# Sixteen tile numbers in one register load: how VectorE and TensorE learn where a chunk of edges belongs

## The chip, the cores and the metric

The kernel runs on one core of one Trainium2 chip. The metric is the device time of one execution in microseconds (us), as the median of several runs. The profile is of one more execution, recorded by the hardware profiler.

Beside each engine that computes stands a sequencer, the part that reads the program: it works out addresses in registers, waits for semaphores, and hands the instructions over to its engine. The trace shows a sequencer's own instructions under names with a q (DVEq for VectorE's, PEldq for TensorE's).

## The reference: four graph layers with sums over edges

A graph of 3125 nodes with 256 features and 50000 edges, sorted by target, goes through four residual layers. What matters here is the sum over edges that all of them hold:

```python
def _L0_gnn_ref(x, edge_row, edge_col, adj_val, weight, bias):
    support = x @ weight
    msgs = adj_val[:, None] * support[edge_col]
    output = jax.ops.segment_sum(msgs, edge_row, num_segments=x.shape[0])
    return output + bias
...
def _L3_gnn_ref(feature, src, dst, W_s, W_t, W_attn, W_fc, b_fc):
    proj_s = feature @ W_s.T
    proj_t = feature @ W_t.T
    z = proj_s[src] + proj_t[dst]
    z = jnp.where(z >= 0, z, NEG_SLOPE * z)
    e = (z @ W_attn.T)[:, 0]
    m = jax.ops.segment_max(e, src, num_segments=n)
    ...
    msg = feature[src] * alpha[:, None]
    agg = jax.ops.segment_sum(msg, dst, num_segments=n)
    return agg @ W_fc.T + b_fc
```

Layer 1 sums twice (256 and 512 wide), layer 2 twice, layer 3 makes attention scores for the edges and then a weighted sum.

## The kernel before: passes over 416 chunks of edges

The nodes lie in 25 tiles of 125 (TILES). The edges are dealt into 416 chunks (CHUNKS) of up to 128, so that all edges of a chunk have their node in the same tile. Which tile that is, is found on the chip, and written as 416 whole numbers to partition 0 of `dst_tile_i` (chunks by target) and `src_tile_i` (by source).

Seven passes go over the 416 chunks, one after the other. In each, GpSimd gathers the 128 rows of a chunk with one indirect DMA (`gathers`, L898) into one of 16 buffers in G. Four chunks' row numbers at a time are copied to `stage` first, by ScalarE (L870) or, in the last pass, by VectorE (L878), once the chunks that used those buffers are summed.

- **Passes 1 to 5** are `sum_over_edges`. VectorE builds a 0/1 (or weighted) selector of the chunk's 128 edges by the tile's 125 nodes (L910, L912), four chunks ahead. TensorE multiplies it with the gathered rows into one of four PSUM banks (L961). VectorE adds the bank to the rows of the tile in `x` or `acc` (L995, L997): `add`, which asks `tile_of` for the tile's number first. In passes 1 and 2 other work runs beside it (`aside`): L1225, L1233, L1251 and L1215 bring edge data into the chunks' order.
- **Pass 6** makes the attention scores. For each chunk TensorE spreads the own tile's projections over the edges (`expand`, L1509), for which TensorE asks `tile_of`, adds the gathered rows (L1512), and turns selectors (`turn`, L1494) and score grids (`turn_grid`, L1579).
- **Pass 7** makes the scores again, weighs, and sums: TensorE asks `tile_of` for `expand` (L1509), turns (L1494) and multiplies (L1765). VectorE scores (L1519, L1528), and adds a chunk five behind (`add`, L1814), for which it asks `tile_of` too.

`run_steps` writes a pass as 26 iterations of 16 chunks (GROUP): the first and the last written out, those between in a loop on each engine, closed by the branch at L89 (with `aside`) or L100.

`tile_of` (L917) loads one number from SBUF into a register of the asking engine (TENSOR_LOAD), and tests it against 0 and 24 (FUSED_REGOPS and SEQ_ASSERT). In the loops an ALU_OP or a short FUSED_REGOPS works out the address ahead of it.

Of the kernel before, what the change touches and what calls it, by code (L numbers as in the profile page):

```python
# [37 lines left out]
TILES = NODES // P  # L38
COLS = EDGES // P
SLOTS = 128  # L40
GROUP = 16
# [92 lines left out]
def col(buf, i, n=1, parts=P):  # L134

    if isinstance(i, int):
        return buf[0:parts, i:i + n]
    return buf[0:parts, bass.ds(i, n)]

def gnn(nc, x_in, src_in, dst_in, ew_in, L0_W, L0_b, g1, be1, g2, be2, Wm1, bm1, W1, b1, W2, b2, Wm2, bm2,
        Ws, bs, L2_W1, L2_b1, L2_W2, L2_b2, L3_Ws, L3_Wt, L3_wa, L3_Wfc, L3_bfc, out):
    ctx = ExitStack()
    with ctx:
# [761 lines left out]
        def build_selector(dve, local, weight, it, r):  # L906

            c = it * GROUP + r
            if weight is None:
# [2 lines left out]
            return nc.vector.tensor_scalar(sel[:, r % NSEL, :], iota_n[:, 0:P], col(local, c, 1, 128),  # L912
                                           col(weight, c, 1, 128), ALU.is_equal, ALU.mult)

        def tile_of(eng, tile_i, it, r):

            return eng.value_load(col(tile_i, it * GROUP + r, 1, 1), min_val=0, max_val=TILES - 1)  # L917

        bias_spread, bias_added = sem("bias_spread"), sem("bias_added")
        spreads = [0]  # L920
# [15 lines left out]
        def sum_over_edges(table, width, weight=None, by_source=False, biases=(), dest=None, aside=(), prelude=None,  # L936
# [11 lines left out]
            with nc.Block() as block:  # L948
# [33 lines left out]
                @block.vector  # L982
                def _(dve):
                    def build(it, r):
                        wait_if(dve, summed, it * GROUP + (before + r + 1 - NSEL))
                        build_selector(dve, local, weight, it, r).then_inc(built, 1)

                    def add(it, r):
                        tile = tile_of(dve, tile_i, it, r)
                        dve.wait_ge(summed, it * GROUP + (before + r + 1))  # L990
                        wait_if(dve, added, it * GROUP + (before + r))
                        row = at(acc if dest is None else dest, tile, 0, width)
                        summed_in = bank[r % NPS][0:P, 0:width]
                        if scale is None:
                            nc.vector.tensor_tensor(row, summed_in, row, ALU.add).then_inc(added, 1)  # L995
                        else:
                            nc.vector.scalar_tensor_tensor(row, summed_in, col(scale, tile), row, ALU.mult, ALU.add)\  # L997
                                .then_inc(added, 1)

                    def step(it, r):  # L1000
                        if valid(it, r + 4):
                            build(it, r + 4)
                        if valid(it, r):
                            add(it, r)
                    if prelude is not None:
                        prelude[0](dve)
                    if biases:
                        add_biases(dve, 7)
                    run_steps(dve, 4, 0, step, beside(dve, aside, 1))
                    if epilogue is not None:  # L1010
                        epilogue(dve)
# [547 lines left out]
        with nc.Block() as block:  # L1559
# [12 lines left out]
            @block.tensor  # L1572
            def _(pe):
                def turn_grid(it, r):
                    q, k = r // QUAD % 2, r % QUAD
                    pe.wait_ge(gridded, it * GROUP + (r + 1))
                    if k == 0:
                        wait_if(pe, g_summed, it * GROUP + (r - QUAD))
                    nc.tensor.transpose(bank[6 + q][0:P, k * SLOTS:(k + 1) * SLOTS], grid[r % NPS], ident[:, :])\  # L1579
                        .then_inc(g_turned, 1)  # L1580

                def step(it, r):
                    if valid(it, r + 1):
                        expand(pe, acc, tile_of(pe, src_tile_i, it, r + 1), it, r + 1, uses1, 0, WPT, True)
                    if valid(it, r + 3):
                        turn(pe, it, r + 3, 0)
                    if valid(it, r - 4):
                        turn_grid(it, r - 4)
                pe.wait_ge(rows_built, 4)
                for k, row in enumerate((chunk_row, last_row)):  # L1590
                    for j in range(PARTS):
                        last = nc.tensor.transpose(bank[7][0:PART, (PARTS * k + j) * TILES:(PARTS * k + j + 1) * TILES],
                                                   row[:, j * PART:(j + 1) * PART], ident[0:TILES, 0:TILES])
                last.then_inc(rows_turned, 1)
                pe.wait_ge(rows_built, 5)
                run_steps(pe, 3, 4, step)
# [158 lines left out]
        with nc.Block() as block:  # L1755
# [4 lines left out]
            @block.tensor  # L1760
            def _(pe):
                def multiply(it, r):
                    pe.wait_ge(weighed, it * GROUP + (r + 1))
                    wait_if(pe, added, it * GROUP + (before + r - 1))
                    nc.tensor.matmul(bank[6 + r % 2][0:P, 0:D], own_sel[r % GROUP],  # L1765
                                     gathered(WSRC, r, WPT, WPT + D), start=True, stop=True).then_inc(summed, 1)

                def step(it, r):
                    if valid(it, r + 1):
                        expand(pe, hbuf, tile_of(pe, dst_tile_i, it, r + 1), it, r + 1, uses2, CHUNKS, WSRC, r % 2 == 0)  # L1770
                    if valid(it, r + 3):
                        turn(pe, it, r + 3, CHUNKS)
                    if valid(it, r - 4):
                        multiply(it, r - 4)
                spread_biases(pe, (bfc_r[0:1, :],), 7)
                pe.wait_ge(bias_added, spreads[0])
                run_steps(pe, 3, 4, step)
# [92 lines left out]
```

## Time and profile before

| | |
|---|---|
| median of 3 runs | 4968.95 us (4966.28 to 4973.63) |
| the profiled execution's own time | 4972.78 us |
| its span in the trace | 4971.1 us |
| busy: TensorE matmul, VectorE, ScalarE, GpSimd | 86%, 66%, 32%, 63% of the span |
| seven passes, first to last gather | 509.4 to 1056.6, 1133.1 to 1692.1, 1796.5 to 2315.9, 2560.5 to 3079.5, 3123.2 to 3649.8, 3734.9 to 4268.9, 4338.5 to 4925.4 us |

The passes take some 3.9 ms of the span. An engine's share of busy time says nothing of its sequencer: register instructions, loads into registers and waits are not counted as busy.

### The profile page before, as it was taken

The page shows a single profiled execution, that of the slowest core. Times are in us where ns is not written, and L with a number is a line of the kernel's source. Part 1 is how long each engine was busy: PE and PEld are TensorE (multiplying, and loading weights), DVE is VectorE, ACT ScalarE, POOL GpSimd, SP SyncE. Part 2 cuts the span into 40 slices and gives each one's busy share as a digit, 9 for nine tenths or more (in the row PEclk, how much of TensorE's full clock was granted, in tenths as well). Part 3 has the DMA queues.
Part 4 walks back from the last instruction along what each step waited for, and adds up shares of the span by engine and source line. Part 5 has one row for each costly group of instructions (what it writes and reads, how often), then busy time and mean ns, then how long its engine had stood idle before and what let it go on. Part 6 is the DMA issues. An engine that isn't in the chain of part 4 may idle for free. (4 is left out here: it accounts for less than half of the span.)

```text
span 4971.1 us, 95013 instructions
## 1 busy us (share of the span) xinstructions
PE 4298.2 (86%) x14285; PEld 2478.9 (50%) x14286; DVE 3290.7 (66%) x9215; ACT 1575.1 (32%) x5824; POOL 3115.2 (63%) x3148
## 2 busy tenths in 40 slices
PE   2999899948999988888978898788988999799996
PEld 1666455525555422222453334333347777577775
DVE  5676889977888657775345555655545666477775
ACT  5533222232222210000230001000026777566665
POOL 2884677736777447774037775677727777366664
PEclk9999999979999999999985556665579999899998
DMA  2100333323333257774023333333324333266665
GB/s 80 28 2 8 90 98 99 99 69 100 98 96 95 79 147 210 210 209 139 0 67 105 104 105 96 99 104 105 105 65 124 102 104 103 81 185 187 186 187 149
DMA packets 212831, 536.40 MB, mean 108 GB/s; under 512 B 57350, under 2 KB 88288, under 8 KB 212759
## 3 DMA queue, kind: packets, MB, share of 16 engines
q0 software_dynamic: 173600, 492.91, 35.8%
q1 hardware_dynamic: 35338, 41.28, 2.6%
q10 hardware_dynamic: 3820, 1.43, 0.1%
q8 instruction: 23, 0.38, 0.0%
q14 instruction: 50, 0.40, 0.0%
HBM read 501.79 MB, written 33.38 MB: 108 GB/s over the span
## 5 line engine op out<-in xcount | busy, mean ns | idle before, releaser
L898 POOL DMA_INDIRECT G<-table,stage x2080 | 2008.4, 966 | 1193.9 <-issue 666.9
L961 PE MATMUL bank<-G,sel 128*125 128x256 f32 (+2 forms) x4160 | 1874.7, 543 | 214.0 <-DMA G<-table,stage 107.4
L961 PEld LDWEIGHTS bank<-G,sel 128*125 128x125 f32 x4160 | 827.4, 230 | 1342.9 <-DVE sel L912 450.7
L995 DVE TENSOR_TENSOR acc<-bank,acc 125x257 f32 (+2 forms) x1248 | 641.2, 514 | 443.7 <-PE bank L961 348.0
L1215 PE MATMUL bank<-G,acc 125*128 125x416 f32 x1600 | 719.0, 530 | 155.9 <-ACT acc L1251 84.5
L898 POOL DMA_INDIRECT G<-table_src,stage x416 | 402.0, 966 | 254.5 <-DVE stage L878 153.9
L870 ACT ACTIVATE stage<-src_idx 128x4 int32 (+1 forms) x416 | 82.6, 201 | 1503.7 <-PE bank L961 1465.4
L1251 ACT ACTIVATE acc<-acc,G 125x128 f32<-125x128 f32 x800 | 281.6, 392 | 781.3 <-DVE acc L1225 772.5
L898 POOL DMA_INDIRECT G<-table_pt,stage x416 | 406.5, 977 | 129.3 <-issue 127.0
L1215 PEld LDWEIGHTS bank<-G,acc 125*128 125x128 f32 x1600 | 270.1, 189 | 298.6 <-issue 178.1
L1528 DVE SCALAR_TENSOR_TENSOR G<-bank,wa_b 128x258 f32<-128x258 f32 x624 | 264.4, 424 | 203.1 <-PE bank L1512 195.6
L594 POOL DMA_INDIRECT records_s<-acc x225 | 296.4, 1317 | 149.4 <-issue 149.4
L1512 PE MATMUL bank<-G,ident 128*128 128x258 f32 x1248 | 376.2, 382 | 0.0
L1233 DVE TENSOR_SCALAR G<-iota_n,G 125x416 f32<-125x416 f32 x800 | 370.6, 463 | 0.0
L997 DVE SCALAR_TENSOR_TENSOR x<-bank,small,x 125x256 f32 x416 | 201.2, 484 | 206.1 <-PE bank L961 147.6
L1509 PE MATMUL bank<-acc 125*128 x832 | 270.1, 406 | 39.7 <-ACT acc L1500 21.3
L1509 PE MATMUL bank<-hbuf,acc 125*128 x832 | 271.5, 408 | 35.9 <-ACT acc L1503 19.4
L912 DVE TENSOR_SCALAR sel<-iota_n,dst_loc,ew 128x125 f32<-128x125 f32 x832 | 287.8, 347 | 9.3 <-issue 8.4
L910 DVE TENSOR_SCALAR sel<-iota_n,dst_loc 128x125 f32<-128x125 f32 x832 | 243.7, 294 | 34.9 <-PEq L527 34.9
L1512 PEld LDWEIGHTS bank<-G,ident 128*128 128x128 f32 x1248 | 239.4, 192 | 35.3
L1765 PE MATMUL bank<-G,acc 128*125 128x256 f32 x832 | 252.1, 384 | 0.8 <-DVE x L1814 0.8
L1814 DVE TENSOR_TENSOR x<-bank,x 125x256 f32 x416 | 176.1, 423 | 102.2 <-PE bank L1765 58.9
(280 smaller groups left out, 5679.4 us busy)
## 6 DMA issues: line engine op xcount, KB each, us to landing
G<-table,stage POOLq DMA_INDIRECT x2080, 2.8
G<-table_pt,stage POOLq DMA_INDIRECT x416, 2.8
G<-table_src,stage POOLq DMA_INDIRECT x416, 3.4
table<-acc SPq DMA_DIRECT2D x25, 250.0 KB
table<-acc SPq DMA_DIRECT2D x50, 125.0 KB
records_s<-acc POOLq DMA_INDIRECT x225, 2.6
table_pt<-hbuf SPq DMA_DIRECT2D x25, 126.0 KB
table_src<-acc SPq DMA_DIRECT2D x1, 3149.4 KB
```

Source lines behind the costliest of these rows:

```text
L594: pool.indirect_dma_start(records_s, bass.IndirectOffsetOnAxis(ap=adr_s[:, c:c + 1], axis=0), rec_in_s[:, c, :], None).then_inc(sent[h], 16)
L898: pool.indirect_dma_start(gathered(width, r), None, table, bass.IndirectOffsetOnAxis(ap=stage[:, r:r + 1], axis=0))\
L912: return nc.vector.tensor_scalar(sel[:, r % NSEL, :], iota_n[:, 0:P], col(local, c, 1, 128), col(weight, c, 1, 128), ALU.is_equal, ALU.mult)
L961: nc.tensor.matmul(bank[r % NPS][0:P, 0:width], sel[:, r % NSEL, :], gathered(width, r), start=True, stop=True).then_inc(summed, 1)
L995: nc.vector.tensor_tensor(row, summed_in, row, ALU.add).then_inc(added, 1)
L1215: nc.tensor.matmul(bank[into][:, 0:CHUNKS], aside_part[:, r % 8, :], aside_chunk[:, r % 4, :], start=isinstance(j, int) and j == 0, stop=i ...
L1233: nc.vector.tensor_scalar(aside_chunk[:, r % 4, :], iota_n[0:P, :], col(chunk_d, j), None, ALU.is_equal)\
L1251: nc.scalar.activation(aside_part[:, r % 8, :], aside_hot[:, r % 8, :], ACT.Copy, scale=col(values, j))\
L1509: last = nc.tensor.matmul(bank[r % NPS][:, 0:WPT], turned_sel[r % NPS], at(own_rows, tile, 0, WPT), start=True, stop=not on_pe)
L1512: last = nc.tensor.matmul(bank[r % NPS][:, 0:WPT], ident[:, :], gathered(width, r, 0, WPT), start=False, stop=True)
L1528: nc.vector.scalar_tensor_tensor(z, bank[r % NPS][:, 0:WPT] if on_pe else z, 0.0, wa_b[:, :], ALU.max, ALU.mult, accum_out=escore[:, c:c + ...
L1765: nc.tensor.matmul(bank[6 + r % 2][0:P, 0:D], own_sel[r % GROUP], gathered(WSRC, r, WPT, WPT + D), start=True, stop=True).then_inc(summed, 1)
```

## The change: one load for sixteen numbers

```diff
+        tiles_on = {eng: [eng.alloc_register(f"tile{r}") for r in range(GROUP)] for eng in (nc.vector, nc.tensor)}
+
         def tile_of(eng, tile_i, it, r):
 
-            return eng.value_load(col(tile_i, it * GROUP + r, 1, 1), min_val=0, max_val=TILES - 1)
+            if r % GROUP == 0:
+                eng.reg_load(tiles_on[eng], col(tile_i, it * GROUP + r, GROUP, 1))
+            return eng.snap(tiles_on[eng][r % GROUP], min_val=0, max_val=TILES - 1)
```

```order
L912 TENSOR_SCALAR sel<-iota_n,src_loc,ew_s 128x125
L917 ISA
L917 TENSOR_LOAD src_tile_i
L917 ISA x2
L990 REGISTER_ALU
L995 ISA
L995 TENSOR_TENSOR x<-bank0,x 125x256
L1233 ISA
L1233 TENSOR_SCALAR G<-iota_n,G 125x416
```

and the same chunk and the one behind it now:

```order
L920 ISA
L920 TENSOR_LOAD src_tile_i
L921 ISA
L999 ISA
L999 TENSOR_TENSOR x<-bank0,x 125x256
L1237 ISA
L1237 TENSOR_SCALAR G<-iota_n,G 125x416
L63 REGISTER_ALU
L912 ISA
L912 TENSOR_SCALAR sel<-iota_n,src_loc,ew_s 128x125
L921 ISA
L999 ISA
```

The load stands at the first chunk only; the second has one piece of register work (L921) where the load, its address and the two pieces of the test stood. From some chunk on the copy is a plain register move, which this listing does not print.

TensorE's instructions in the loop of pass 7, two chunks, before:

```order
L917 ISA
L917 TENSOR_LOAD dst_tile_i
L917 ISA x2
L1509 ISA
L1509 MATMUL bank<-hbuf,acc 128x258
L1493 REGISTER_ALU
L1494 MATMUL bank<-ident,acc 125x128
L63 REGISTER_ALU
L1765 MATMUL bank<-G,acc 125x256
L917 ISA
L917 TENSOR_LOAD dst_tile_i
L917 ISA x2
```

and now, at the end of the iteration, where the load stands:

```order
L1769 MATMUL bank<-G,acc 125x256
L920 ISA
L920 TENSOR_LOAD dst_tile_i
L1511 REGISTER_ALU
L1513 ISA
L1513 MATMUL bank<-hbuf,acc 128x258
L1497 REGISTER_ALU
L1498 MATMUL bank<-ident,acc 125x128
```

Fifteen of sixteen loads are gone from TensorE's row of instructions; the sixteenth stands ahead of the last `expand` of an iteration and holds up what follows on this sequencer: that chunk's `expand`, the next `turn` and `multiply`, and the next iteration.

## Rows read from the trace of the kernel before

**Rows 1.** Who waited for whom, 512 to 1070 us (pass 1): total us, times, longest

```profile
POOL G L898 <- issue: 141.1, 413, 1.9
...
DVE x L995 <- issue: 26.2, 128, 0.4
```

**Rows 2.** The same view, 1740 to 2320 us (pass 3)

```profile
POOL G L898 <- issue: 126.4, 415, 0.3
```

**Rows 3.** The same view, 3735 to 4280 us (pass 6)

```profile
POOL G L898 <- issue: 127.0, 412, 1.5
```

**Rows 4.** The same view, 1125 to 1690 us (pass 2)

```profile
POOL G L898 <- issue: 145.8, 412, 1.9
```

**Rows 5.** The same view, 4345 to 4940 us (pass 7)

```profile
POOL G L898 <- issue: 99.4, 315, 1.9
POOL G L898 <- DVE stage L878: 85.3, 96, 3.0
```

**Rows 6.** Busy time of the engines in passes 1, 2 and 7, with instructions

```profile
512.00:1070.00 558.00, 501.67 (x1632) 292.47 (x1632) 500.63 (x1348) 140.13 (x501) 404.49 (x414) 0.98 0.33 98
...
1125.00:1690.00 565.00, 518.39 (x1768) 312.42 (x1768) 471.64 (x1341) 154.60 (x554) 410.82 (x414) 0.99 0.36 97
...
4345.00:4940.00 595.00, 553.69 (x2496) 418.19 (x2496) 457.16 (x1661) 399.22 (x1664) 397.00 (x411) 0.99 0.67 183
```

**Rows 7.** Loop branches of VectorE's sequencer, passes 1, 2, 7: ns min/median/max, first and last start

```profile
L89 DVEq COMPARE_BRANCH  x23: 50/56/74, 562.9 to 1030.0; - x23
...
L89 DVEq COMPARE_BRANCH  x17: 50/56/56, 1312.3 to 1665.7; - x17
...
L100 DVEq COMPARE_BRANCH  x24: 50/56/73, 4391.6 to 4913.0; - x24
```

**Rows 8.** Line 917 (`tile_of`), whole run, by sequencer and instruction

```profile
L917 DVEq FUSED_REGOPS  x3328: 53/190/206, 512.3 to 4936.6; - x196
L917 DVEq SEQ_ASSERT  x2496: 23/23/41, 512.6 to 4936.9; - x192
L917 DVEq TENSOR_LOAD <-dst_tile_i x2080: 296/303/335, 1132.4 to 4936.3; - x190
L917 PEldq FUSED_REGOPS  x1552: 42/151/174, 3739.7 to 4930.6; - x194
...
L917 PEldq TENSOR_LOAD <-src_tile_i x416: 295/301/1533, 3738.2 to 4272.8; - x139
```

**Rows 9.** A register move on VectorE's sequencer, from line 89

```profile
L89 DVEq MOVE  x2: 36/40/43, 541.6 to 1157.2; - x2
```

**Rows 10.** Timeline of VectorE in pass 1: start, duration, instruction

```profile
802.43 0.42 DVE L995 TENSOR_TENSOR x<-bank,x 125x256 f32 x1 [0.22 <-PE bank L961]
802.77 0.68 DVE L1225 TENSOR_TENSOR acc<-iota_n,G 125x512 f32<-125x512 f32 x1
803.37 0.43 DVE L1233 TENSOR_SCALAR G<-iota_n,G 125x416 f32<-125x416 f32 x1
803.72 0.34 DVE L912 TENSOR_SCALAR sel<-iota_n,src_loc,ew_s 128x125 f32<-128x125 f32 x1
803.98 0.42 DVE L995 TENSOR_TENSOR x<-bank,x 125x256 f32 x1
```

**Rows 11.** Timeline of TensorE in pass 7

```profile
4601.66 0.59 PE L1765 MATMUL bank<-G,acc 128*125 128x256 f32 x2
...
4602.76 0.60 PE L1512 MATMUL bank<-G,ident 128*128 128x258 f32 x2
4603.20 0.27 PE L1494 MATMUL bank<-ident,acc 128*125 128x128 f32 x1
4603.31 0.59 PE L1765 MATMUL bank<-G,acc 128*125 128x256 f32 x2
4603.74 0.60 PE L1509 MATMUL bank<-hbuf,acc 125*128 x2
4604.18 0.27 PE L1494 MATMUL bank<-ident,acc 128*125 128x128 f32 x1
```

**Rows 12.** Line 917 on TensorE's sequencer, 4601.2 to 4602.1 us

```profile
L917 PEldq TENSOR_LOAD <-dst_tile_i x1: 298/298/298, 4601.4 to 4601.4; - x1
```

## The prediction, made before the changed kernel ran

> **What bounds the kernel now.** I read the waits first, pass by pass, looking for the engine that waits for nobody. In pass 3 that is GpSimd: between gathers it only ever has "issue" ahead of it, 126.4 us over 415 gathers, 0.305 us each [rows 2]. Pass 6 is alike: 127.0 over 412 [rows 3]. That 0.305 us is the price of starting a gather and no wait. Passes 4 and 5 look like pass 3. So passes 3 to 6 go at GpSimd's own pace, and what VectorE or TensorE saves there can move no gather.
>
> Passes 1, 2 and 7 differ. Their gathers should cost 414 x 0.305 = 126.3, 412 x 0.305 = 125.7 and 411 x 0.305 = 125.4 us of issue. The rows show 141.1 [rows 1], 145.8 [rows 4] and, in pass 7, 99.4 plus 85.3 spent waiting for `stage` = 184.7 us [rows 5]. GpSimd is held up for **15, 20 and 59 us**, 94 in all. That is the most that faster consumers can bring in the passes themselves.
>
> The lengths of the iterations say the same. Differences of the loop branches give (1030.0 - 562.9) / 22 = 21.2 us, (1665.7 - 1312.3) / 16 = 22.1 us and (4913.0 - 4391.6) / 23 = 22.7 us for sixteen chunks [rows 7]. GpSimd's own pace is its mean gather plus 0.305: (404.49 / 414 + 0.305) x 16 = 20.5, (410.82 / 414 + 0.305) x 16 = 20.8 and (397.00 / 411 + 0.305) x 16 = 20.3 us [rows 6].
>
> Who holds GpSimd up? Busy times do not show it, since a sequencer's work isn't in them. In pass 1 VectorE sat idle ahead of L995 for 26.2 us with nothing but "issue" to blame [rows 1]: its sequencer had not delivered. What it does for `tile_of` is a load of 303 ns, the test of 190 ns, the assert of 23 ns and an address of some 53 ns [rows 8], 0.57 us in each chunk of 1.3 us, plus the small gaps between sequencer instructions. TensorE's does the same with 301 and 151 ns [rows 8], in passes 6 and 7.
>
> **The change, part by part.** (1) *Fifteen of sixteen loads, and all tests, go.* VectorE's sequencer loses 0.57 us and gains a move of 40 ns [rows 9] or a register operation of some 53 ns [rows 8], so about 0.5 us in each chunk, 8 us in an iteration of 21 to 23. TensorE's gains 0.30 + 0.15 less a move, 0.4 us in each chunk. In passes 1 and 2 that alone puts VectorE's sequencer far below GpSimd's 20.5 us, and in pass 7 both.
>
> (2) *The engines themselves come next.* In pass 1, from one L995 to the next with L1225 between, VectorE takes 803.98 - 802.43 = 1.55 us, of which L1225 is 803.37 - 802.77 = 0.60 [rows 10]. Four chunks hold one L1225: 4 x 0.95 + 0.60 = 4.4, so 17.6 us an iteration, under 20.5. In pass 7 TensorE runs L1512 0.44, L1494 0.11, L1765 0.43 and L1509 0.44 us apart when nothing is in its way [rows 11]; L1512 comes for every second chunk, so (0.11 + 0.43 + 0.44 + 0.22) x 16 = 19.2 us, under 20.3. For pass 6 I estimate from the same spacings, with L1512 in each chunk and a second turn in the place of L1765, (0.44 + 0.44 + 0.11 + 0.11) x 16 = 17.6 us.
>
> (3) *What a load of sixteen costs, T, is the unknown.* The trace has only loads of one. The lower bound is one load's row, 0.303 us, as if fifteen more numbers came along for nothing. The upper bound is sixteen loads, 16 x 0.303 = 4.85 us. If each number is fetched by a trip of its own inside one instruction, a part of the 303 ns is paid once and the rest sixteen times. The once-only part is like that of a register instruction, between 53 and 190 ns [rows 8]. That gives 0.053 + 16 x 0.250 = 4.05 and 0.190 + 16 x 0.113 = 2.0 us. I take the middle, **T = 3 us**: a sequencer that needs 190 ns to test one number does its work step by step, and I expect the same of the load.
>
> The Trainium skill bears on this, in "Runtime: NRT & Kernel Launch", Instruction fetch mechanics: a load into registers costs about 200 ns a register even in bulk. By it the estimate would be 3.2 us for sixteen, and no run here shows it yet. "DMA: Bandwidth & Descriptors", Latency and other measured facts, gives such a load a floor of about 600 ns, which the trace contradicts with 303 ns.
>
> (4) *A stall of T hits the engine in one piece.* Instructions queued behind the load wait. When the load starts at 4601.4 [rows 12], TensorE has work until 4601.66 + 0.59 = 4602.25 [rows 11]. So some 0.9 us are covered, and the engine loses T - 0.9 = 2.1 us once in sixteen chunks. I take the same cover for VectorE. Then VectorE in pass 1 needs 17.6 + 2.1 = 19.7 us, still under 20.5; the gathers of up to twelve chunks that are staged ahead carry GpSimd through the stall. Pass 2 likewise. Passes 3 to 5 do less on VectorE. TensorE in pass 6: 17.6 + 2.1 = 19.7, under GpSimd's pace. In pass 7 TensorE needs 19.2 + 2.1 = 21.3 us, more than 20.3, so **TensorE becomes the bound there**, and the gain is 22.7 - 21.3 = 1.4 us in each of some 25 iterations, 35 us. VectorE stalls in the same pass too, five chunks later; four banks lie between them, and I take 5 us off for what gets through: 30 us.
>
> (5) *Ends of passes.* Behind the last gather the consumers finish what they are behind; with shorter chunks some 4 us over three passes, an estimate.
>
> **Sum.** 15 + 20 + 0 + 30 + 4 = 69 us less. The profiled execution took 4972.8 us, 3.8 above the median of the runs. 4972.8 - 69 = 4903.8, and against the median **4900 us**.
>
> **The rivals.**
> - *The load of sixteen is nearly free* (T under 1 us, or up to 2): then GpSimd sets the pace in all passes, 15 + 20 + 55 + 4 = 94 us, **4875 us**. For it: 303 ns for four bytes is mostly a fixed trip, and sixteen numbers lie side by side. Against it: the step-by-step look of the sequencers. Chance 0.25.
> - *Slower*: the load costs what sixteen do, T = 4.85 us. Then TensorE loses 3.95 us in one piece: pass 6 needs 17.6 + 3.95 = 21.55 against 20.5 now, 25 x 1.05 = 26 us more, and pass 7 19.2 + 3.95 = 23.2 against 22.7, 12 us more and as much again if VectorE's stall comes on top. Pass 1 needs 21.55 against 21.2, 8 us more; pass 2 gains at most 13. Together **5000 us**, in a range of 4990 to 5050. It decides from T of about 4.5 us: there pass 7 and pass 1 are even, and pass 6 loses what pass 2 gains. For it: no row shows a load that is cheaper in bulk. Chance 0.13.
> - *No change*: T between 4.2 and 4.5 us, or another chain (the turned selector that TensorE waits for from ScalarE, the `stage` copy on VectorE) holds pass 7 at 22.7 us while passes 1 and 2 run into slower gathers: a busier VectorE might lengthen them, since their mean is already 0.98 and 0.99 us there, against 0.97 in pass 7 [rows 6]. **4965 us**. Chance 0.07.
> - The forecast, each number by a trip of its own, T of 2 to 4 us: 4880 to 4955. Chance 0.55.
>
> **How the numbers follow.** A measurement of this kernel can tell about 0.2%, 10 us, from no change. Faster holds the forecast and the first rival, 0.8; same 0.07; slower 0.13. The range reaches from the free load, with a little for what I have not seen, 4860, to the forecast's slow end, 4960; what lies above is the 0.13 and part of the no-change case.
>
> **What would show it.** L920 has 156 and 52 loads, and their median is T: 3 us by me, under 1 by the first rival, 4.8 by the second. GpSimd's issue in passes 1 and 2 falls to 126 us. The wait for `stage` in pass 7 falls from 85 us to about 40 by me, to nearly nothing by the first rival. Iterations: 20.5, 20.8 and 21.3 us in passes 1, 2 and 7, while pass 6 stays at 20.5. TensorE shows one gap of 2 us for each iteration of passes 6 and 7. I am wrong if T lies outside 2 to 4 us, if gathers get longer, or if passes 1 and 2 were not held by the sequencer.

## The result: 2.2% faster, and the profile after

The changed kernel takes 4860.61 us (median; 4858.02 to 4863.11) against 4968.9 us, a ratio of 0.978 with a 95% interval of 0.9768 to 0.9793. That is 108 us less, where 69 were forecast. Its profiled execution took 4858.02 us, with a span of 4856.3 us.

The first thing to look up is T, the load of sixteen. These are the rows of L920 by sequencer; they answer to [rows 8].

```profile
L920 DVEq TENSOR_LOAD <-dst_tile_i x130: 1096/1101/1129, 1115.2 to 4807.1; - x130
...
L920 PEldq TENSOR_LOAD <-dst_tile_i x26: 1102/1108/1174, 4284.7 to 4798.1; - x26
```

T is 1.10 us, not 3. The range of the prediction was 2 to 4 us, so its own sign of being wrong is met. One load of sixteen costs what fewer than four single ones did. The register work behind it is a move or a short register operation:

```profile
L921 DVEq FUSED_REGOPS  x1877: 51/51/58, 543.8 to 4798.3; - x188
L921 PEldq MOVE  x736: 29/29/38, 3686.9 to 4816.5; - x184
L921 DVEq MOVE  x619: 36/36/43, 512.7 to 4822.2; - x155
```

Next, who holds GpSimd up. These are the waits of passes 1, 2 and 7 (windows 511 to 1045, 1114 to 1652 and 4276 to 4830 us), to be laid beside [rows 1], [rows 4] and [rows 5].

```profile
POOL G L898 <- issue: 126.6, 415, 0.5
```

```profile
POOL G L898 <- issue: 126.4, 415, 0.3
...
POOL G L898 <- ACT stage L870: 74.5, 1, 74.5
```

```profile
POOL G L898 <- DVE stage L878: 91.5, 72, 67.0
...
POOL G L898 <- issue: 106.7, 344, 1.3
```

In passes 1 and 2 the issue is back at 0.305 us for each gather: GpSimd waits for nobody any more. The one wait of 74.5 us in pass 2 is for the pass to begin, and so is the 67.0 of pass 7. Without it pass 7 has 24.5 + 106.7 = 131.2 us for 415 gathers, 4.6 us more than the bare issue, where it was 59 more.

Lengths from the first gather to the last (starts read from the trace; before from the table ahead of the prediction):

| pass | 1 | 2 | 3 | 4 | 5 | 6 | 7 |
|---|---|---|---|---|---|---|---|
| before, us | 547.2 | 559.0 | 519.4 | 519.0 | 526.6 | 534.0 | 586.9 |
| after, us | 531.5 | 532.1 | 519.1 | 518.9 | 525.2 | 529.1 | 536.1 |
| less | 15.7 | 26.9 | 0.3 | 0.1 | 1.4 | 4.9 | 50.8 |

Together 100 us of the 115 by which the spans differ. The rest lies between the passes, most of it between the last gather of pass 2 and the first of pass 3: 104.4 us before and 96.5 after. With VectorE's change alone it is 95.6 (run e1), without it 104.4 (run e2), so it depends on what VectorE's sequencer has to do. It is not a plain gain of the relief, though: runs e3 and e9, which relieve VectorE too, have 102.0 and 102.2. What sets this stretch was not taken apart.

The gathers themselves changed as well. Summed over a pass, the waits of GpSimd beyond its issue fell by 15, 21, 1.5 and 55 us in passes 1, 2, 6 and 7; the durations of the gathers fell by 0.7, 6.7 and 3.3 us in passes 1, 2 and 6 and rose by 3.9 in pass 7, where their mean went from 966 to 976 ns. That is why pass 2 gave 27 us and pass 7 only 51.

### The profile page after: what moved, and what is told of

Same layout as the page of the kernel before. It is cut to its first block and busy times, and to the rows that moved or that the text cites. A ratio compares the mean times of both kernels' runs of the same rounds, so it can differ in the third digit from the quotient of the medians.

```text
span 4856.3 us, 84123 instructions
## 1 busy us (share of the span) xinstructions
PE 4307.9 (89%) x14285; PEld 2488.1 (51%) x14286; DVE 3247.0 (67%) x9215; ACT 1572.4 (32%) x5824; POOL 3107.4 (64%) x3148
## 5 line engine op out<-in xcount | busy, mean ns | idle before, releaser
L965 PE MATMUL bank<-G,sel 128*125 128x256 f32 (+2 forms) x4160 | 1925.2, 556 | 211.1 <-DMA G<-table,stage 101.7
L965 PEld LDWEIGHTS bank<-G,sel 128*125 128x125 f32 x4160 | 793.3, 231 | 1450.9 <-DVE sel L912 586.0
L999 DVE TENSOR_TENSOR acc<-bank,acc 125x257 f32 (+2 forms) x1248 | 639.6, 512 | 431.8 <-PE bank L965 390.6
L1219 PE MATMUL bank<-G,acc 125*128 125x416 f32 x1600 | 700.9, 519 | 85.3 <-ACT acc L1255 82.9
L898 POOL DMA_INDIRECT G<-table_src,stage x416 | 405.9, 976 | 198.2 <-issue 106.7
L1219 PEld LDWEIGHTS bank<-G,acc 125*128 125x128 f32 x1600 | 296.0, 191 | 152.7 <-ACT acc L1255 87.4
L910 DVE TENSOR_SCALAR sel<-iota_n,dst_loc 128x125 f32<-128x125 f32 x832 | 256.5, 309 | 34.7 <-PEq L527 34.7
L1513 PE MATMUL bank<-hbuf,acc 125*128 x832 | 257.1, 390 | 8.5 <-DVE G L1532 6.3
L1498 PE MATMUL bank<-ident,acc 128*125 128x128 f32 x832 | 227.2, 274 | 8.7 <-DVE acc L1493 8.7
```

Source lines behind the costliest of these rows:

```text
L898: pool.indirect_dma_start(gathered(width, r), None, table, bass.IndirectOffsetOnAxis(ap=stage[:, r:r + 1], axis=0))\
L965: nc.tensor.matmul(bank[r % NPS][0:P, 0:width], sel[:, r % NSEL, :], gathered(width, r), start=True, stop=True).then_inc(summed, 1)
L1219: nc.tensor.matmul(bank[into][:, 0:CHUNKS], aside_part[:, r % 8, :], aside_chunk[:, r % 4, :], start=isinstance(j, int) and j == 0, stop=i ...
L1498: nc.tensor.transpose(bank[4 + r % 2][0:P, 0:SLOTS], own_sel[r % GROUP], ident[:, :]).then_inc(a_turned, 1)
L1513: last = nc.tensor.matmul(bank[r % NPS][:, 0:WPT], turned_sel[r % NPS], at(own_rows, tile, 0, WPT), start=True, stop=not on_pe)
```

## The experiments

All times are compared with runs of the kernel before on the same chip, whose medians are 4966 to 4972 us. Lengths of passes are from first to last gather, read from the traces.

**e1: sixteen at a time on VectorE alone.**

```diff
+            if eng is nc.tensor:
+                return eng.value_load(col(tile_i, it * GROUP + r, 1, 1), min_val=0, max_val=TILES - 1)
             if r % GROUP == 0:
```

> Only VectorE loads sixteen at a time; TensorE keeps one load and one test for each chunk. Theory A (GpSimd sets the pace, and a sequencer with too much work held it up): passes 1 and 2 shorten as in the changed kernel, by 16 and 27 us, pass 6 keeps its 534 us, and the stretch between passes 2 and 3 gives the same 8 us. In pass 7 both sequencers were nearly full, so one of them alone gives some 30 of 51 us: about 4890 us. Rival B (in pass 7 TensorE's sequencer alone set the pace): pass 7 stays at 587 us, about 4915 us. Rival C (VectorE's alone did): pass 7 at 536 us, about 4865 us.

Measured: 4917.56 us, ratio 0.9901 (0.9883 to 0.9919). Passes 1 and 2 take 532.0 and 532.2 us, as in the changed kernel; pass 6 keeps 533.8. Pass 7 takes 586.1: VectorE's relief brings nothing there. Theory A's "some 30 us" is wrong for this run, rival B's 4915 right.

**e2: sixteen at a time on TensorE alone.**

```diff
+            if eng is nc.vector:
+                return eng.value_load(col(tile_i, it * GROUP + r, 1, 1), min_val=0, max_val=TILES - 1)
             if r % GROUP == 0:
```

> Only TensorE loads sixteen at a time; VectorE keeps one load and one test for each chunk. Theory A: passes 1 and 2 stay at 547 and 559 us, pass 6 loses 5 us as in the changed kernel, pass 7 some 30 us: about 4934 us. Rival B: pass 7 at 536 us, about 4912 us. Rival C: pass 7 stays at 587 us, about 4964 us.

Measured: 4936.65 us, ratio 0.9933 (0.9915 to 0.9951). Passes 1 and 2 are as before (547.5 and 559.1 us), pass 6 takes 528.9 and pass 7 557.7: as theory A had it, and not as B. The two runs together fit neither A nor B. The limits of pass 7 lie one inside the other, as its loop branches show. First VectorE's relieved alone (e1), then TensorE's alone (e2):

```profile
L100 DVEq COMPARE_BRANCH  x24: 50/56/73, 4335.5 to 4855.7; - x24
```

```profile
L100 DVEq COMPARE_BRANCH  x24: 50/56/73, 4387.7 to 4880.4; - x24
```

(4855.7 - 4335.5) / 23 = 22.6 us an iteration, and (4880.4 - 4387.7) / 23 = 21.4. Which sequencer held the pass is seen in who sat idle with nothing but "issue" to blame: TensorE's weight loads (PEld) ahead of `expand`, or VectorE ahead of `add`. First e1 (4336 to 4856 us), then e2 (4340 to 4900 us):

```profile
PEld bank L1515 <- issue: 105.4, 219, 0.9
...
DVE x L1820 <- issue: 0.7, 1, 0.7
```

```profile
DVE x L1820 <- issue: 45.7, 147, 0.4
...
PEld bank L1515 <- issue: 35.8, 50, 1.4
```

TensorE's sequencer held pass 7 at 22.7 us [rows 7]; under it lay VectorE's, at 21.4; under that GpSimd. Only relief in that order brings anything.

**e3: one load a chunk as before, without the test.**

```diff
-            if r % GROUP == 0:
-                eng.reg_load(tiles_on[eng], col(tile_i, it * GROUP + r, GROUP, 1))
+            eng.reg_load(tiles_on[eng][r % GROUP], col(tile_i, it * GROUP + r, 1, 1))
             return eng.snap(tiles_on[eng][r % GROUP], min_val=0, max_val=TILES - 1)
```

> One load for each chunk as before, but into a kept register and copied, without the test of the number (190 and 23 ns on VectorE, 151 and 18 on TensorE). Theory A: VectorE's sequencer is relieved of about 0.2 us a chunk, 3.5 us an iteration, and 21.2 and 22.1 less 3.5 lie below the 20.5 of GpSimd, so passes 1 and 2 already reach 532 us, and pass 7 comes to 540 to 550: about 4875 us. Rival D (the time follows the sequencer work that is removed, whoever sets the pace): about a third of the 108 us, 4930 us.

Measured: 4875.99 us, ratio 0.9815 (0.9797 to 0.9832), as theory A had it. **Some 90 of the 108 us come without any load being saved.** Pass 1 takes 528.3 us and pass 2 530.4, less than in the changed kernel; pass 7 takes 557.6, and not the 540 to 550 expected. There GpSimd waits for 13 us beyond its issue, and its gathers take 1007 ns instead of 976, as the costliest groups on GpSimd show (e3, then the changed kernel):

```profile
L898 POOL DMA_INDIRECT G<-table_src,stage x416 | 419.1, 1007 | 209.1 <-issue 120.3 <-DVE stage L878 88.8
```

```profile
L898 POOL DMA_INDIRECT G<-table_src,stage x416 | 405.9, 976 | 198.2 <-issue 106.7 <-DVE stage L878 91.5
```

The first makes 8.5 us of the difference to the changed kernel, the second 13. An iteration of this pass takes 21.4 us as in e2, but not for the same reason: here TensorE's sequencer, with a load for each chunk, is the one that is late (4290 to 4850 us), and the view has no row of VectorE idle on "issue" ahead of `add`.

```profile
PEld bank L1512 <- issue: 58.5, 127, 0.6
```

**e4: the load of sixteen three times over.**

```diff
             if r % GROUP == 0:
-                eng.reg_load(tiles_on[eng], col(tile_i, it * GROUP + r, GROUP, 1))
+                for _again in range(3):
+                    eng.reg_load(tiles_on[eng], col(tile_i, it * GROUP + r, GROUP, 1))
```

> The load of sixteen is issued three times in a row at the first chunk of sixteen, so the sequencers stand for 3.3 us in one piece, near the T = 3 us of the prediction. Theory A with the stall model of the prediction (stream of the engine plus stall less 0.9 us of cover, against GpSimd's pace): pass 7 needs 19.2 + 2.4 = 21.6 us an iteration against 20.5, 27 us more than the changed kernel, the other passes nothing: about 4888 us. Rival E (buffers and queued work hide stalls of this size): 4861 us. Rival F (a stall is paid in full wherever it stands in passes 1, 2, 6 and 7): 4 x 26 x 2.2, 229 us more, 5090 us.

Measured: 4862.76 us, ratio 0.9788 (0.977 to 0.9805). It says nothing on a stall. The trace has 130 + 26 loads on VectorE, as the changed kernel has: a load whose registers are written again before they are read was dropped when the program was compiled. It serves as a second measurement of the changed kernel. Run e7 mends it.

**e5: one load of sixteen, each number tested.**

```diff
-            return eng.snap(tiles_on[eng][r % GROUP], min_val=0, max_val=TILES - 1)
+            tile = eng.snap(tiles_on[eng][r % GROUP])
+            return nc.s_assert_within(tile, 0, TILES - 1)
```

> One load of sixteen, as in the changed kernel, but each number is tested again at each chunk (the 190 and 23 ns that the change took away). Theory A (nested limits: GpSimd sets the pace as soon as each sequencer has a little room): a sequencer loses 0.34 us of load a chunk and gains 1.1 us once in sixteen, 4 us an iteration, which is more than the 0.7 to 2.4 us that passes 1, 2 and 7 were over GpSimd's pace: passes 1 and 2 at 530 to 533 us, pass 7 at 536 to 545, about 4865 us. Rival D (time follows the work removed; the test is a good third of it): about 4900 us. Rival G (run e3 shows that the test was what mattered, since the test waits for the load's result and is slow for another reason): hardly better than before, 4950 us.

Measured: 4897.87 us, ratio 0.9852 (0.9836 to 0.9869): rival D's number, not A's. But pass by pass it isn't D: pass 1 takes 532.2 and pass 2 536.3 us, nearly all of their gain, while pass 6 takes 536.5 and pass 7 560.6. A was wrong in thinking there was room enough in pass 7 for the test and a stall of 1.1 us together: GpSimd waits there for 23 us beyond its issue, against 4.7 in the changed kernel. In passes 2 and 6 it waits for nobody; the 4 and 7 us over the changed kernel are longer gathers (987 ns in both, against 977 and 969). The saved loads alone bring some 74 us and the saved test alone some 90, of 108: in pass 1 either is enough, and in pass 2 nearly.

**e6: four loads of four numbers, no test.**

```diff
-            if r % GROUP == 0:
-                eng.reg_load(tiles_on[eng], col(tile_i, it * GROUP + r, GROUP, 1))
+            if r % 4 == 0:
+                k = r % GROUP
+                eng.reg_load(tiles_on[eng][k:k + 4], col(tile_i, it * GROUP + r, 4, 1))
```

> Four loads of four numbers for sixteen chunks, no test. If a load costs 0.25 us and 0.053 for each number, as 0.303 for one and 1.10 for sixteen say, these take 0.46 us, less than the work that is queued, so TensorE's gap of 0.3 to 0.5 us in each iteration of passes 6 and 7 goes. Theory A: pass 7 gains at most 25 x 0.3, 7 us, the rest nothing: 4854 us. Rival H (the single stall of 1.1 us costs nothing because GpSimd sets the pace): 4860 us. Rival I (four loads are more sequencer work, 1.86 against 1.1 us): 4870 us.

Measured: **4838.08 us**, ratio 0.9733 (0.9717 to 0.9749): the fastest, and 23 us below the changed kernel, where 7 were expected. A load of four took 344 ns on VectorE and 332 on TensorE:

```profile
L921 DVEq TENSOR_LOAD <-dst_tile_i x520: 339/344/365, 1111.2 to 4801.1; - x174
...
L921 PEldq TENSOR_LOAD <-dst_tile_i x104: 328/332/352, 4275.1 to 4793.6; - x104
```

Pass 7 is 9.6 us shorter than in the changed kernel (526.5), passes 1 and 2 4.7 and 5.2 (526.8 and 526.9). In all three GpSimd waits for hardly anybody, here as in the changed kernel; what shrinks is the gather itself, from 976 to 956 ns in pass 7:

```profile
L898 POOL DMA_INDIRECT G<-table_src,stage x416 | 397.8, 956 | 196.8 <-issue 101.9 <-DVE stage L878 94.8
```

416 gathers x 20 ns are 8 of the 9.6 us. TensorE's gap of some 0.3 us in each iteration of pass 7 goes too, as expected, but that is not where the time is.

**e7: a real stall, three loads of sixteen.** A register of each load is kept and used.

```diff
+        kept_on = {eng: [eng.alloc_register(f"kept{r}") for r in range(2)] for eng in (nc.vector, nc.tensor)}
...
             if r % GROUP == 0:
+                for k in range(2):
+                    eng.reg_load(tiles_on[eng], col(tile_i, it * GROUP + r, GROUP, 1))
+                    eng.reg_mov(kept[k], tiles_on[eng][k])
                 eng.reg_load(tiles_on[eng], col(tile_i, it * GROUP + r, GROUP, 1))
-            return eng.snap(tiles_on[eng][r % GROUP], min_val=0, max_val=TILES - 1)
+            own = kept[r % GROUP] if r % GROUP < 2 else tiles_on[eng][r % GROUP]
+            return eng.snap(own, min_val=0, max_val=TILES - 1)
```

> The load of sixteen three times in a row, with a register of each kept and used, so that none is dropped when the program is compiled (in run e4 the spare ones were, it was the changed kernel again): a stall of 3.4 us in one piece, close to the 3 us of the prediction. Theory A with the prediction's stall model: pass 7 at 19.2 + 2.5 = 21.7 us an iteration against 20.5, 30 us more; pass 6 at 20.1 and passes 1 and 2 at 20.1 stay under GpSimd's pace: about 4891 us. Rival E (queued work and buffers hide it): 4861 us. Rival F (paid in full in passes 1, 2, 6 and 7, 4 x 26 x 2.3): 5100 us.

Measured: 5160.78 us, ratio 1.038 (1.0362 to 1.0397). The stall model of the prediction is refuted by 270 us. The passes take 567 (1), 602 (2), 545 (6) and 707 us (7), that is 36, 70, 16 and 171 more than in the changed kernel. Rival F's sum, 5100, is nearer, but its cause is not: it had the stall paid in full in each of these passes, and pass 6 pays 0.4 us an iteration for 3.4. The loop branches in pass 7 are 27.4 us apart instead of the 21.7 expected:

```profile
L100 DVEq COMPARE_BRANCH  x24: 50/56/73, 4471.5 to 5100.7; - x24
```

Why pass 7 pays so much, the waits of its 23 iterations say (4472 to 5100 us):

```profile
DVE x L1824 <- issue: 66.1, 23, 2.9
...
PE bank L1519 <- issue: 64.7, 23, 2.8
...
PE bank L1775 <- DVE x L1824: 46.7, 23, 2.1
```

TensorE stands twice in an iteration. 2.8 us are for its own loads, near the 2.5 that the model charged. Another 2.0 are for VectorE's: `multiply` (L1775) waits for a bank that `add` (L1824) has not emptied, because VectorE's sequencer is in its own loads (the first row: `add` comes 2.9 us late with nothing but "issue" to blame). The four banks between the two do not absorb it. The clock that TensorE was granted in this pass is 0.90, against 0.99 in the changed kernel; run e8 shows how that comes about. The stream of 19.2 us and the two gaps make 24.0, and the clock, at a tenth of the iteration at most, up to 2.7 more (an estimate); the rest of the 27.4 stays open. So do the 36 and 70 us of passes 1 and 2, where VectorE alone has the loads; 13 of the 36 are longer gathers.

**e8: five loads of sixteen in a row** (the same edit with 4 in place of 2).

> The same five times: a stall of 5.6 us, somewhat over the 4.85 us of sixteen single loads. Theory A with the stall model: streams plus 4.7 us are 22.3, 22.3, 22.3 and 23.9 us in passes 1, 2, 6 and 7 against 20.5, 20.5, 20.35 and 20.5: 45 + 45 + 49 + 85 = 224 us more than the changed kernel, about 5085 us. Rival E: up to 4900 us. Rival F: 4 x 26 x 4.5, about 5330 us.

Measured: 5636.57 us, ratio 1.134 (1.1321 to 1.1359), some 550 us above theory A's number. An iteration takes 25.6, 27.3, 25.1 and 34.1 us in passes 1, 2, 6 and 7 against the 22.3, 22.3, 22.3 and 23.9 expected. The timeline of TensorE in pass 7 shows the first cause of it:

```profile
5118.26 0.60 PE L1519 MATMUL bank<-hbuf,acc 125*128 x2
...
5119.24 0.59 PE L1775 MATMUL bank<-G,acc 128*125 128x256 f32 x2
5125.15 1.22 PE L1519 MATMUL bank<-hbuf,acc 125*128 x2 [5.32 <-issue]
...
5127.24 1.06 PE L1519 MATMUL bank<-hbuf,acc 125*128 x2
5128.10 1.05 PE L1522 MATMUL bank<-G,ident 128*128 128x258 f32 x2
...
5129.52 0.60 PE L1519 MATMUL bank<-hbuf,acc 125*128 x2
5129.96 0.27 PE L1504 MATMUL bank<-ident,acc 128*125 128x128 f32 x1
```

The loads start at 5118.6 and end at 5124.7. The engine is idle for 5.3 us, and then a pair of matmuls takes 0.86 us to the next (5127.24 to 5128.10) where it took 0.44 before (5118.26 to 5118.70, L1519 to L1522) and takes 0.44 again from 5129.52. The windows before, in and behind it show the granted clock in the third column from the end:

```profile
5112.00:5118.00 6.00, 6.00 (x30) 5.10 (x30) 4.54 (x17) 4.28 (x19) 3.98 (x4) 1.00 0.44 106
...
5125.10:5128.90 3.80, 3.75 (x9) 3.05 (x10) 1.31 (x5) 0.76 (x3) 0.00 (x0) 0.50 0.04 16
5129.00:5134.00 5.00, 5.00 (x27) 4.42 (x26) 3.69 (x14) 3.92 (x16) 2.92 (x4) 1.00 0.31 77
```

The engine had been idle for 5.3 us, the granted clock fell from 1.00 to 0.50, that is from 2.4 to 1.2 GHz, and TensorE did its next 3.8 us of work at half speed, which loses some 1.9 us (an estimate from these rows). "TensorE: Matmul & The Clock Gate", Part 1, of the Trainium skill says that an idle TensorE is put to the lower clock, and the trace agrees. In the changed kernel the gap in each iteration of pass 7 is 0.3 to 0.4 us and the clock of the pass is 0.99.

**e9: two loads of eight numbers** (the edit of e6 with 8 for 4).

> Two loads of eight numbers for sixteen chunks, no test. One number took 303 ns, four 344, sixteen 1101. If the cost goes by numbers beyond four (63 ns each) a load of eight takes about 0.60 us, if it goes by trips of four numbers (252 ns each) the same 0.60, and if only a load of sixteen is slow, for another reason, about 0.40. With 0.6 us the stall is under the 0.9 us of queued work: about 4842 us, between the 4838 of four and the 4861 of sixteen, and nearer to four. Rival (bunched work matters, not the gap): halfway, 4850 us.

Measured: 4844.44 us, ratio 0.9745 (0.9729 to 0.9761). A load of eight takes 598 ns:

```profile
L921 DVEq TENSOR_LOAD <-dst_tile_i x260: 591/598/620, 1113.2 to 4805.9; - x130
```

Pass 7 takes 527.0 us, as with loads of four; passes 1 and 2 take 528.5 and 529.8. The time is 2 us from theory A's 4842 and 6 from the rival's 4850. Nearly 6 us of what its profiled execution has over e6's lie between passes 2 and 3 (102.2 us against 96.3).

**e10 and e11: the stall of five loads on TensorE alone, on VectorE alone.**

```diff
-                for k in range(4):
+                for k in range(4 if eng is nc.tensor else 0):
```

> The stall of 5.6 us on TensorE alone, VectorE as in the changed kernel. In run e8, with both, an iteration of pass 7 took 34.1 us against 20.5. Theory J (the stalls of the two engines follow one another, since each empties the other's queue): each alone gives about half of the 13.6 us, so pass 7 at 26 to 28 us an iteration; pass 6 at 24.9 as in e8; passes 1 and 2 at 20.5: about 4861 + 25 x (4.5 + 6.5) = 5136 us. Rival K (the longer of the two decides): one of e10 and e11 has 34 us in pass 7.

> The stall of 5.6 us on VectorE alone. Theory J: passes 1 and 2 as in e8 (25.6 and 27.3 us an iteration, 120 and 150 us more), pass 6 at 20.4, pass 7 at 26 to 28 us: about 4861 + 120 + 150 + 165 = 5296 us. Rival K: pass 7 at 34 us in one of the two runs.

Measured, one run each: 5163.26 and 5331.78 us, 27 and 36 above theory J's numbers. The loop branches of pass 7, first e10, then e11, then e8 with both:

```profile
L100 DVEq COMPARE_BRANCH  x24: 50/56/73, 4469.9 to 5097.9; - x24
```

```profile
L100 DVEq COMPARE_BRANCH  x24: 50/56/73, 4637.4 to 5265.7; - x24
```

```profile
L100 DVEq COMPARE_BRANCH  x24: 50/56/73, 4778.7 to 5563.8; - x24
```

27.3, 27.3 and 34.1 us an iteration. From the changed kernel's 20.6, each stall alone adds 6.7, both add 13.5: they add up in full, as theory J had it. They stand apart in the iteration (in e8 VectorE's loads start at 5100.2 and TensorE's at 5118.6 us), and TensorE stands for either: for 5.3 us in e10, and in e11, where its own sequencer has no stall, for 4.4 us on VectorE's `add`. Its granted clock in pass 7 is 0.87 in both runs and 0.79 in e8. Other passes pay less: from the changed kernel's 20.2, 20.5 and 20.2 us, pass 1 adds 5.4 and pass 2 6.8 (e11), and pass 6 adds 4.7 (e10). GpSimd does not get ahead in the meantime either: in e8 it waits for `stage` for 6.5 to 6.9 us twice in an iteration, since the copy to `stage` stands on VectorE behind the stalled instructions.

```profile
5112.79 0.94 POOL L898 DMA_INDIRECT G<-table_src,stage  x1 [6.46 <-DVE stage L878]
...
5130.17 0.94 POOL L898 DMA_INDIRECT G<-table_src,stage  x1 [6.92 <-DVE stage L878]
```

## Why the prediction was right in kind and wrong in size

- *GpSimd sets the pace, and sequencers held it up in passes 1, 2 and 7.* Right. Its waits beyond the issue were 94 us and are some 5 now, and passes 3 and 4 did not move, pass 5 by 1.4 us. Pass 6 gave 5 us that were forecast as none: its iteration fell from 20.5 to 20.2 us, 3 us of it through shorter gathers. An engine that waits for nobody can still be slowed, and the reading "can move no gather" had left that out.
- *Which sequencer.* The prediction had VectorE's in passes 1 and 2 (e1 and e2 show it) and both in pass 7. There they are nested: TensorE's first, VectorE's 1.2 us an iteration under it.
- *The cost of a load of sixteen, T = 3 us.* **This is the term that was mis-sized**: T is 1.10 us. The range that the prediction worked out for "a trip for each number", 2.0 to 4.05 us, does not hold the value: fifteen more numbers cost 0.80 us, 53 ns each on the mean, where the prediction had 113 at the least. By its own model a T of 1.1 leaves a stall of 0.2 us, TensorE needs 19.4 us in pass 7, GpSimd sets the pace there, and the 30 us of pass 7 become 55: 94 us in the sum instead of 69, of 108 measured. Four, eight and sixteen numbers took 344, 598 and 1101 ns, which is 92 + 252 x the number of fours within 2 ns; one number took 303, where that gives 344. A trip for each four is one reading of it, 63 ns for each number beyond the fourth another, and these points do not tell them apart; two, twelve or other numbers were not measured. The 200 ns a register of the Trainium skill ("Runtime: NRT & Kernel Launch", Instruction fetch mechanics), by which the estimate was 3.2 us for sixteen, is not what the trace shows for numbers in SBUF; the page speaks of loads from HBM.
- *The forecast would have been wrong at its own T.* For T = 3 the prediction charged a stall with T less 0.9 us, to one engine, against a stream that runs undisturbed. Run e7, with 3.4 us, took 5161 us, not 4891: the change would have been 3.8% **slower**. So it was luck that the forecast came out on the right side: a T too long and a stall too cheap stood against each other. What failed is step (4). The size of TensorE's own gap was right (2.8 us for 2.5), but the 5 us that it took off for VectorE's stall were far too few: TensorE stands for that one too, 2.0 us in each iteration, 47 in 23 iterations (e7), the two add up (e10, e11), and the idle engine's clock falls to a half for the next microseconds (e8). Passes 1 and 2, which were to hide the stall, paid for it as well. The slower rival was priced at 5000 us and its turning point at T of about 4.5 us; both follow from that step and are too mild. The turning point lies below 3.4 us.
- *The first rival*, T up to 2 us and 4875 us, is the one that happened, with 14 us more: pass 2 gave 27 us for 20, pass 6 5 for none, the stretches between passes 15 for 4, pass 7 51 for 55. Of these 7 in pass 2, 3 in pass 6 and the 4 missing in pass 7 are gathers that changed in length.
- *What part of the change brings the time.* The prediction put the load first and the test behind it. By e3 and e5 the test's share is the greater: without it and with every load kept the kernel gains some 90 us. The loss of the test is no part of the idea of loading sixteen at a time; it came with the copy.
- *"A busier VectorE might lengthen gathers".* Named under "no change" and real, though small: e6 gains some 8 us in pass 7 through shorter gathers. "If gathers get longer" was a sign of being wrong, and in pass 7 they did, by 10 ns on the mean.

## What to carry to other kernels

Count the sequencers' work as an engine of its own: loads into registers, address arithmetic and bounds tests, with the gaps between them, are in no busy share, and VectorE, busy for 66% of the span, was held by its sequencer in passes 1 and 2. Look at what a helper adds beside the load: the test of a loaded number cost VectorE's sequencer 0.21 us beside a load of 0.30, and in pass 1 taking either away was enough. Batch register loads, but in small portions: four numbers came for 344 ns and left TensorE no regular gap, sixteen for 1101 ns in one piece. A stall of a few microseconds can cost little where another engine sets the pace with room to spare (pass 6 of e7: 0.4 us for 3.4) and more than its length where two engines feed each other through a few buffers (pass 7: 6.7 us for 5.6), once for each engine that has one, with TensorE's clock on top.

## What the runs showed of the hardware

- A load of one number from SBUF into a register takes 303 ns, of four 344, eight 598, sixteen 1101, the same on VectorE's and TensorE's sequencers within 12 ns (before, e6, e9 and the changed kernel).
- After 5.3 us of idleness TensorE's granted clock was 0.50 for its next 3.8 us of work and 1.00 after that (e8).
- An indirect gather of 128 rows holds GpSimd for 946 ns in the middle and 940 at the least, and its mean in pass 7 was 956, 966, 976 and 1007 ns in e6, before, after and e3, with the same gathers and the same work on VectorE in another rhythm. Which instruction of VectorE lengthens it was not tried. A coincidence can be read from e3's trace: VectorE was at L1522 (the sum of a bank and G) for 37% of the time of the 151 gathers of pass 7 that took over 1000 ns, and for 5% of the time of the 264 that took at most 960.
